# Moving the experts with few tokens out of the dense loop into gathered slots

### What is the reference?

```python
def moe(hidden_states, ...):                       # T = 4096 tokens, H = 128
    shared = silu(x @ sg_w.T) * (x @ su_w.T) @ sd_w.T
    scores = sigmoid(x @ gate_w.T) + gate_bias     # E = 64 experts, G = 8 groups
    group_scores = scores.reshape(T, G, E // G).max(axis=-1)
    _, sel_groups = top_k(group_scores, TG)        # TG = 4
    masked_scores = scores * mask                  # 0 outside the chosen groups
    topk_w, topk_i = top_k(masked_scores, K)       # K = 6
    topk_w = topk_w / (topk_w.sum(axis=-1, keepdims=True) + 1e-08)
    comb = zeros((T, E)).at[arange(T)[:, None], topk_i].add(topk_w)
    h = silu(einsum('th,eih->eti', x, eg_w)) * einsum('th,eih->eti', x, eu_w)   # i = 64
    routed = einsum('eti,ehi,te->th', h, ed_w, comb)
    return shared + routed

sa, ca, ga, sb, cb, gb = (silu(c) @ wmod) in six parts; |ga|, |gb| raised to at least 0.25
h = layernorm(x) * (1 + ca) + sa
x = x + ga * attention(h, Wk, Wq, Wv)              # causal, one head, 16 batches of 256 rows
h = layernorm(x) * (1 + cb) + sb
x = x + gb * moe(h)                                # everything float32
```

### What does the change do?

The tokens of each expert are counted (a product of ones with the mask of the chosen experts), and the experts that got any are ranked by their count. Of the ten lowest, those up to rank 8 whose counts add up to at most 512, and those of rank 9 and 10 whose counts add up to at most 1024, are called rare and leave the list of dense experts. A row of 704 floats for every token (normalised row, combine weights, the three modulation vectors of its batch, residual row) is written to a table in DRAM during the attention stage, and the residual rows also to a second array. The rare experts' tokens get slots, 512 for the first eight experts and 512 for the last two; VectorE and TensorE compute the slots and their inverse in pass 0, GpSimd gathers the rows of the table into 8 blocks of 128 slots in passes 1 and 2, and between pass 2 and pass 3 six units (five pairs of experts on 512 slots, the last pair also on the other 512) are computed with plain fp32 products. The result, gated and added to the residual row, is scattered back to the second array, from which the residual is loaded again before the output. There are now four static passes, a loop of two passes per turn that runs at least once, one more pass, and the last pass.

```diff
...
-LIST = E + 2
-MAX_LOOPS = (LIST - 2) // 4
+STATIC_PASSES, TAIL_PASSES = 4, 2
+FIXED = 2 * (STATIC_PASSES + TAIL_PASSES)
+MAX_LOOPS = -(-(E + 2 - FIXED) // 4)
+LIST = FIXED + 4 * MAX_LOOPS
...
+SLOTS = 2 * CT
+SB_ = SLOTS // P
+RARE1, RARE = 8, 10
+RPAIRS = RARE // 2
+RUNITS = RPAIRS + 1
...
+            def store_x2(c):
+                sp.wait_ge(x2_done, c + 1)
+                sp.dma_start(tab_v[:, tiles(c), ROW_X2:ROW_X2 + D], x_all[:, tiles(c), :]).then_inc(tab_x2_out, 16)
+                sp.dma_start(x2_v[:, tiles(c), :], x_all[:, tiles(c), :]).then_inc(x2_out, 16)
+                for b in range(BPC * c, BPC * (c + 1)):
+                    sp.dma_start(tab[SEQ * b:SEQ * (b + 1), ROW_CB:ROW_CB + 3 * D],
+                                 mod_dram[b:b + 1, :].broadcast_to([SEQ, 3 * D])).then_inc(tab_mod_out, 16)
+            def store_xn(c):
+                sp.wait_ge(xn_done[1], c + 1)
+                sp.dma_start(tab_v[:, tiles(c), ROW_XN:ROW_XN + D], xn[1][:]).then_inc(tab_xn_out, 16)
+            def store_comb_rows(c):
+                sp.wait_ge(comb_done, c + 1)
+                sp.dma_start(tab_v[:, tiles(c), ROW_COMB:ROW_COMB + E], comb[:]).then_inc(tab_comb_out, 16)
...
+            for i in range(NC_ + 2):
+                if i < NC_:
+                    store_x2(i)
+                if i == 3:
+                    sp.wait_ge(acc_zero, 1)
+                    sp.dma_start(tab[TOKENS:TOKENS + P, :], acc[:, FP32_STEPS * CT:FP32_STEPS * CT + ROW]
+                                 ).then_inc(pad_rows_out, 16)
+                if 1 <= i <= NC_:
+                    store_xn(i - 1)
+                if i >= 3:
+                    store_comb_rows(i - 3)
+                    store_comb(i - 3)
...
+            def load_rare_comb(h):
+                w = slice(CT * h, CT * (h + 1))
+                sp.wait_ge(rare_combT_done, h + 1)
+                sp.dma_start(rare_dram[0:E, w], rare_combT[h]).then_inc(rare_comb_out[h], 16)
+                sp.wait_ge(rare_comb_out[h], 16)
+                sp.wait_ge(rare_zero_out, 16)
+                for r in range(RARE if h == 0 else 2):
+                    r = r if h == 0 else RARE - 2 + r
+                    e, k, half = sp.value_load(rare_list[0:1, r:r + 1], min_val=0, max_val=E), r // 2, INTER * (r % 2)
+                    sp.dma_start(rare_b[k][h][half:half + INTER, :],
+                                 rare_dram[bass.ds(e, 1), w].broadcast_to([INTER, CT])).then_inc(rare_b_in[h], 16)
...
+            load_rare_weights()
+            load_pass(2, 1)
+            load_pass(3, 0)
+            load_rare_comb(0)
+            load_rare_comb(1)
+            last = sp.value_load(ends[0:1, 0:1], min_val=STATIC_PASSES + 2, max_val=STATIC_PASSES + 2 * MAX_LOOPS)
+            with sp.Fori(STATIC_PASSES, last, 2) as q:
                 load_pass(q, 1)
                 load_pass(q + 1, 0)
             load_pass(last, 1)
+            load_pass(last + 1, 0)
+            sp.wait_ge(scattered, 16 * SB_)
+            for c in range(NC_):
+                sp.dma_start(x_all[:, tiles(c), :], x2_v[:, tiles(c), :]).then_inc(x_in[c], 16)
...
+                    if isinstance(at, int) and at == NC_ and c >= 2:
+                        gather(c - 2)
+                    if isinstance(at, int) and at == 2 * NC_ and c < 2:
+                        gather(NC_ - 2 + c)
+                    if isinstance(at, int) and at == 3 * NC_:
+                        if c == 4 or c == 5:
+                            rare_result(c - 4)
+                        if c >= 5:
+                            scatter(c - 5)
+                    if in_tail and c < SB_ - 3:
+                        scatter(c + 3)
...
+                nc.gpsimd.indirect_dma_start(out=rows[b], out_offset=None, in_=tab,
+                                             in_offset=bass.IndirectOffsetOnAxis(ap=index[:, b:b + 1], axis=0)
+                                             ).then_inc(gathered[b // 4], 16)
...
+            def rare_weight(j):
+                if j == 0:
+                    pool.wait_ge(rare_b_in[0], 16 * RARE)
+                if j == RPAIRS:
+                    pool.wait_ge(rare_b_in[1], 32)
+                pool.wait_ge(rare_silu, j + 1)
+                nc.gpsimd.tensor_tensor(weighted[j % 2][:], silu[j % 2][:], rare_b[min(j, RPAIRS - 1)][j // RPAIRS],
+                                        ALU.mult).then_inc(rare_weighted, 1)
...
+            def scatter(b):
+                pool.wait_ge(rare_y, b + 1)
+                wait(pool, scattered, 16 * b)
+                nc.gpsimd.indirect_dma_start(out=x2_dram,
+                                             out_offset=bass.IndirectOffsetOnAxis(ap=index[:, b:b + 1], axis=0),
+                                             in_=rows[b][:, 0:D], in_offset=None).then_inc(scattered, 16)
...
+                wait(act_e, tab_xn_out, 16 * c)
...
+                if q == 1 and c == 0:
+                    pe.wait_ge(hot_done, 1)
+                    for t in range(NT):
+                        ins = nc.tensor.matmul(index_ps, hot_low[:, t, :], hot_high[:, t, :, :].rearrange("p k w -> p (k w)"),
+                                               start=t == 0, stop=t == NT - 1)
+                    ins.then_inc(index_mm, 1)
...
+                if q == 2 and c in (1, 6):
+                    h = (c - 1) // 5
+                    pe.wait_ge(rare_h, h + 1)
+                    for k in range(TPC):
+                        ins = nc.tensor.transpose(rare_ps[h][:, k * P:(k + 1) * P], rows[TPC * h + k][:, 0:D], ident[:])
+                    ins.then_inc(rareT_mm, 1)
+                if q == 2 and c in (2, 7):
+                    h = (c - 2) // 5
+                    pe.wait_ge(rareT_done, h + 1)
+                    for k in range(TPC):
+                        ins = nc.tensor.transpose(rare_ps[h][0:E, k * P:(k + 1) * P],
+                                                  rows[TPC * h + k][:, ROW_COMB:ROW_COMB + E], ident[:])
+                    ins.then_inc(rare_combT_mm, 1)
...
+            def rare_gate_up(j):
+                k, h = min(j, RPAIRS - 1), j // RPAIRS
+                if j == 0:
+                    pe.wait_ge(rare_w_in, 32 * RARE)
+                pe.wait_ge(rareT_done, h + 1)
+                if j < 2:
+                    pe.wait_ge(hidden_done, steps(2 * NC_, NC_ - 2 + j))
+                else:
+                    pe.wait_ge(rare_hidden, j - 1)
+                nc.tensor.matmul(gate_ps[j % 2][:], gu_r[k][:, 0, :], rareT[h], start=True,
+                                 stop=True).then_inc(rare_gate_mm, 1)
+                nc.tensor.matmul(up_ps[j % 2][:], gu_r[k][:, 1, :], rareT[h], start=True, stop=True).then_inc(rare_up_mm, 1)
+            def rare_down(j):
+                k, h = min(j, RPAIRS - 1), j // RPAIRS
+                pe.wait_ge(rare_hidden, j + 1)
+                if j in (0, RPAIRS):
+                    pe.wait_ge(rare_combT_done, h + 1)
+                nc.tensor.matmul(rare_ps[h][:], wd_r[k], hidden_r[j % 2], start=j in (0, RPAIRS),
+                                 stop=j >= RPAIRS - 1).then_inc(rare_down_mm, 1)
...
+            expert_pass(2 * NC_, 1)
+            for j in range(RUNITS):
+                rare_gate_up(j)
+                if j > 0:
+                    rare_down(j - 1)
+            expert_pass(3 * NC_, 0)
+            last = pe.value_load(ends[0:1, 1:2], min_val=(STATIC_PASSES + 2) * NC_,
+                                 max_val=(STATIC_PASSES + 2 * MAX_LOOPS) * NC_)
+            with pe.Fori(STATIC_PASSES * NC_, last, 2 * NC_) as at:
                 expert_pass(at, 1)
                 expert_pass(at + NC_, 0)
+            expert_pass(last, 1)
+            last = last + NC_
...
+            def rare_tables(q, c):
+                wide = [P, NT, RW]
+                if q == 0 and c == 0:
+                    dve.wait_ge(code_copied, 1)
+                    v.tensor_scalar(rare_list[:], rare_list_ps, float(E), None, ALU.add).then_inc(rare_known, 1)
+                    v.tensor_tensor(chosen[:], chosen[:], code_row[:].unsqueeze(1).broadcast_to([P, NT, E]),
+                                    ALU.mult).then_inc(member_step, 1)
+                if q == 0 and c == 1:
+                    dve.wait_ge(member_step, 1)
+                    v.tensor_reduce(member[:], chosen[:], AX_X, ALU.max).then_inc(member_step, 1)
...
+                if q == 0 and c == 6:
+                    dve.wait_ge(hot_step, 5)
+                    v.tensor_tensor(hot_high[:, :, 0, :], high_no[:].unsqueeze(2).broadcast_to(wide),
+                                    place_w[:].unsqueeze(1).broadcast_to(wide), ALU.is_equal).then_inc(hot_step, 1)
+                    v.tensor_tensor(hot_low[:], low_no[:].unsqueeze(2).broadcast_to(wide),
+                                    place_no[:, 0:RW].unsqueeze(1).broadcast_to(wide), ALU.is_equal).then_inc(hot_step, 1)
+                if q == 0 and c == 7:
+                    dve.wait_ge(hot_step, 7)
```

(178 more changed lines are left out.)

308 lines of the change are left out of this document (265 added, 43 removed).

### What did one profiled run look like?

How to read it: one execution, slowest core, us unless ns; L and a number is a source line. 1 busy time by engine, 2 the same in 40 slices (tenths; PEclk the granted TensorE clock), 3 DMA queues, 4 the chain that set the end, 5 groups by cost and what they waited for, 6 DMA issues and landing times.

```text
span 364.3 us, 6276 instructions
## 1 busy us (share of the span) xinstructions
PE 330.8 (91%) x1623; PEld 251.5 (69%) x1623; DVE 311.0 (85%) x872; ACT 214.9 (59%) x452; POOL 222.1 (61%) x226
## 2 busy tenths in 40 slices
PE   8778868888668999999999999999999999999993
PEld 4567657776555667777777777777777777777661
DVE  3776799997796579999999999999999999999564
ACT  1355877666757756565665656565656656565441
POOL 3122366554474568685868777686858687877440
PEclk9999999999969999999999999999999999999998
DMA  4470000000001689192939476674939393855034
GB/s 130 129 186 0 3 1 14 17 1 18 14 16 30 149 162 211 34 216 57 213 76 184 102 150 136 116 169 83 196 56 226 80 198 77 175 113 117 0 104 130
DMA packets 24598, 37.26 MB, mean 102 GB/s; under 512 B 9968, under 2 KB 20352, under 8 KB 21248
## 3 DMA queue, kind: packets, MB, share of 16 engines
q1 hardware_dynamic: 24576, 37.00, 46.4%
HBM read 33.82 MB, written 3.17 MB: 102 GB/s over the span
## 4 chain that ended last, share of the span: by engine, by line
POOL 37%; issue 24%; PE 14%; ACT 11%; DVE 8%; DMA 3%; POOLq 1%; SPq 0%; ACTq 0%; DVEq 0%
POOL weighted L483 29%; ACT xn L521 3%; POOL wd_lo L493 2%; POOL gu_lo L491 2%; DVE hidden L1054 2%; ACT hid_hi L599 2%; ACT probs L548 2%; PE bank L805 2%; PE bank L763 2%; POOL gu_lo L489 2%; PE bank L689 1%; DMA ga_all<-ga_dram 1%; POOL rstd L420 1%; DMA x_all<-x 1%; PE bank L709 1%
## 5 line engine op out<-in xcount | busy, mean ns | idle before, releaser
L483 POOL TENSOR_TENSOR weighted<-silu,comb_b 128x512 f32<-128x512 f32 x104 | 135.4, 1302 | 58.9 <-ACT silu L584 58.7
L584 ACT ACTIVATE silu<-bank 128x512 f32<-128x512 f32 x112 | 67.0, 598 | 46.3 <-PE bank L787 45.9
L785 PE MATMUL bank<-h_hi,gu_lo 128*128 128x512 f32 x224 | 93.4, 417 | 0.3 <-issue 0.2
L1059 DVE TENSOR_TENSOR hid_lo<-hidden,hid_hi 128x512 fp32r<-128x512 f32 x98 | 81.6, 833 | 11.0 <-ACT hid_hi L599 3.2
L786 PE MATMUL bank<-h_lo,gu_hi 128*128 128x512 f32 x224 | 88.7, 396 | 0.0
L787 PE MATMUL bank<-h_hi,gu_hi 128*128 128x512 f32 x224 | 88.6, 395 | 0.0
L599 ACT CAST hid_hi<-hidden 128x512 fp32r<-128x512 f32 x98 | 61.0, 622 | 46.1 <-DVE hidden L1054 45.7
L1054 DVE TENSOR_TENSOR hidden<-bank,weighted 128x512 f32<-128x512 f32 x104 | 70.6, 679 | 6.9 <-POOL weighted L483 6.7
L1066 DVE TENSOR_TENSOR acc<-bank,acc 128x512 f32<-128x512 f32 x106 | 71.5, 675 | 0.1
L785 PEld LDWEIGHTS bank<-h_hi,gu_lo 128*128 128x128 f32 x224 | 42.2, 188 | 24.5 <-DVE hidden L1054 12.9
L787 PEld LDWEIGHTS bank<-h_hi,gu_hi 128*128 128x128 f32 x224 | 42.2, 188 | 10.2
(11 more groups left out here) (168 smaller groups left out, 484.4 us busy)
## 6 DMA issues: line engine op xcount, KB each, us to landing
comb_b<-comb_dram SPq DMA_DIRECT2D x52, 512.0 KB, 6.9
x_all<-x SPq DMA_DIRECT2D x8, 256.0 KB, 6.7
out<-y SPq DMA_DIRECT2D x8, 256.0 KB, 2.3
gu_raw<-w_gu SPq DMA_DIRECT2D x28, 64.0 KB, 4.0
comb_dram<-combT SPq DMA_DIRECT2D x8, 128.0 KB, 2.3
wd_raw<-w_down SPq DMA_DIRECT2D x26, 32.0 KB, 3.2
ga_all<-ga_dram SPq DMA_DIRECT2D x1, 768.0 KB, 6.3
wmod_sb<-wmod SPq DMA_DIRECT2D x1, 384.0 KB, 3.4
```

The lines of the kernel that those rows point to most:

```text
L483: nc.gpsimd.tensor_tensor(weighted[c % 2][:], silu[c % 2][:], comb_b[u][:, chunk_cols(c)], ALU.mult).then_inc(weighted_done, 1)
L584: nc.scalar.activation(silu[c % 2][:], gate_ps[c % 2][:], ACT.Silu).then_inc(silu_done, 1)
L785: nc.tensor.matmul(dst[:], gu_lo[u][:, half, :], hi, start=True, stop=False)
L1059: v.tensor_tensor(hid_lo[c % 2][:], hidden[c % 2][:], hid_hi[c % 2][:], ALU.subtract).then_inc(low_done, 1)
```

### How fast was the old version?

| what | value |
|---|---|
| time, median of 3 runs (lowest to highest) | 368.44 us (365.36 to 370.01) |
| time of the profiled execution, and its span | 366.13 us, 364.3 us |
| granted TensorE clock, mean | 0.986 of full speed |
| busy share: PE, VectorE (DVE), ScalarE (ACT), GpSimd (POOL) | 91%, 85%, 59%, 61% |
| moved by DMA | 37.26 MB, 102 GB/s over the span |
| chain that ended last, largest shares | GpSimd 37%, issue 24%, PE 14%, ScalarE 11%, VectorE 8% |

### What was expected?

The prediction saw TensorE busy 20.00 us in 20 in the dense passes, VectorE 18.95. From 368 us it took 84 us for five passes and added 66 us of new work: 350 us, between 333 and 376.

### Faster or slower?

The kernel now needs 4.4% more time.

The changed kernel takes 383.5 us (median of 4 runs, 381.87 to 386.62) against 367.66 us before the change (median of 4 runs); the ratio is 1.044, with a 95% interval of 1.039 to 1.049. It is slower, where 350 us was forecast. The profiled execution took 382.32 us, with a span of 380.5 us and a mean granted clock of 0.907 (before: 366.13 us, 364.3 us, 0.986).

What follows compares the result with a forecast made beforehand.

Steps and rivals of the forecast that it cites:

- The saving: Dense passes: 16 or fewer experts stay dense, 8 passes of 13; five fewer at 16.85 us remove 84 us.
- the price of the added work: Whole kernel: everything the change adds, mostly on the path, together 66 us.
- Attention stage: Ahead of the experts: ScalarE and GpSimd wait for stores before refilling single buffers, about 9 us over eight chunks.
- Ranking: Ranking of the experts adds 1 us.
- the slot tables in pass 0: VectorE, with only 1 us in 20 free, computes them and lengthens pass 0 by about 9 us.
- Rare units: Six units of three plain fp32 products at 1.05 us each: 19 us, with filling and draining 23 us.
- The wait for the rare combine weights: Rare units' weights can be loaded only behind two dense passes' 2 MB: 4 us of waiting.
- Gathers, scatters, transposes and copies: Passes 1 to 3 and the tail: about 20 us together; GpSimd, for gathers and scatters, has 5 us in 20 free.
- The rival: From the experiments: added work and bytes themselves cost the 100 us, and transfer order is of no account; no chance given.
- the other side: Too few experts fit the slots, a second loop runs, only three passes go: 383 us; slower overall was given 0.16.

### Why was the prediction wrong?

The saving was forecast rightly: the experts fit the slots, 8 passes of 13 are left, and 84.3 us went, against 84 us forecast. The step that failed is the price of the added work, 66 us by the prediction and 100 us in the trace. Above all it is the term for gathers, scatters, transposes and copies, priced by GpSimd's free time; besides it, two waits for small transfers were put too low.

- **Attention stage, 9 us forecast, 13.8 us measured.** The mechanism was named: ScalarE and GpSimd wait for stores before they refill their single buffers. It was a matter of order, not of bytes. The store of the normalised rows was issued right behind 1.28 MB for the next chunk and landed in 7.7 us. With it and the combine rows issued first it landed in 2.3 us, the normalisations took no longer than before the change (69.7 against 69.3 us), and the kernel took 372.2 us, not 383.5. The last chunk was overlooked: there residual and normalisation lie close together (from 95.94 to 100.64 us in the trace before), and the last two normalisations came 10.0 us apart, not 6.3.
- **Ranking, 1 us forecast, 2.2 us measured, and the slot tables in pass 0, 9 us forecast, 10.1 us measured.** Both were close.
- **Rare units, 23 us forecast, 17.6 us measured.** The products were priced at 1.05 us, the length of one record in the trace before; but they overlap, and follow each other every 0.86 us. Four of the eighteen also ran before this stage and one behind it. The first three of the others came 1.7 to 1.9 us apart, at a lower clock.
- **The wait for the rare combine weights, 4 us forecast, 11.9 us measured.** Transfers behind 2 MB were named as the reason, but the size was wrong: a store of 128 KB landed in 9.0 us behind the 2 MB, and then SyncE issued ten loads in 12 us, which the prediction had not counted. With the store issued ahead of the 2 MB it landed in 2.29 us, and the wait was 5.0 us, with a second one of 2 to 3 us at the last unit.
- **Gathers, scatters, transposes and copies, 20 us forecast, 44.9 us measured** (14.9 in pass 1, 9.4 in pass 2, 8.5 in pass 3, 1.2 in the two after it, 11.7 in the pass before the last, less 0.8 in the last). This is the term that failed most. It was priced by the free time of GpSimd, 5 us in 20, as if the new work could fill gaps. But many of the new steps wait for one on another engine, and dense work that stands behind the waiting step in the program waits as well. The order of transfers accounts for 5 of the 44.9 us, in the pass before the last; some 40 us stay with the orders changed, twice the forecast.

Four lines from the waits of the changed kernel show that point (us in total, times, longest). The first two are of 140 to 190 us, passes 0 and 1, the others of 190 to 225 and 220 to 265 us, in pass 2:

```profile
PEld bank L1145 <- DVE tier_in L1497: 5.2, 1, 5.2
...
PE bank L1154 <- DVE hot_high L1524: 5.1, 1, 5.1
...
PEld bank L1161 <- DVE x_all L1542: 3.8, 1, 3.8
...
PEld bank L1161 <- DVE y_both L1550: 3.3, 1, 3.3
```

TensorE, the engine that bounded the passes, stopped 5 us at each of two points for a small product of the slot tables, and 3.8 and 3.3 us ahead of the transposes of gathered rows, which wait for VectorE. With three groups of small transfers issued ahead of large ones (the normalised and combine rows, the rare combine weights, the scatters) the kernel took 358.9 us. With the slots fixed and the tables left out as well it took 347.1 us: 11.8 us for tables of which the prediction saw only VectorE's work in pass 0.

The gathers on GpSimd also go with slower dense steps beside them. From the changed kernel's timeline:

```profile
193.43 0.99 POOL L725 DMA_INDIRECT x_all<-tab,index  x1 [0.16 <-issue]
194.25 2.04 DVE L1467 TENSOR_TENSOR hid_lo<-hidden,hid_hi 128x512 fp32r<-128x512 f32 x1
194.44 1.30 POOL L691 TENSOR_TENSOR weighted<-silu,comb_b 128x512 f32<-128x512 f32 x1
195.69 0.91 POOL L699 TENSOR_TENSOR gu_lo<-gu_raw,gu_hi 128x128 fp32r<-128x128 f32 x1
```

The same two steps in a pass of the kernel before:

```profile
199.29 1.30 POOL L483 TENSOR_TENSOR weighted<-silu,comb_b 128x512 f32<-128x512 f32 x1 [0.83 <-ACT silu L584]
...
200.38 0.77 DVE L1059 TENSOR_TENSOR hid_lo<-hidden,hid_hi 128x512 fp32r<-128x512 f32 x1 [0.16 <-ACT hid_hi L599]
```

Gather, weighting and split (the low part of the next weights) fill GpSimd almost without a gap in the changed kernel, 3.33 us a chunk where 2.1 us was usual. The weighting comes later behind the gather, and VectorE's low part, 0.77 us before, takes 2.04 us. In both kernels it ends 0.55 us after GpSimd's product (196.29 and 195.74 us here, 201.15 and 200.59 us before). The Trainium skill, "SBUF — State Buffer", section "Who interferes with whom", says that a VectorE instruction with two SBUF inputs contends with a GpSimd instruction that reads SBUF, and calls the lock on the ports that they share exclusive. The 0.55 us agree with that, though VectorE's record starts first here (194.25 against 194.44 us), so which of the two was issued first can't be read off. No run leaves the gathers out, so what they cost in all is not shown.

TensorE's granted clock was lower too, 0.907 on average against 0.986. The gate and up products took 428 ns on average where they took 403 ns. Over 432 of them that is some 11 us of TensorE's time, an estimate from the groups on the two pages of the profile; how much of it delayed the end, within the sizes above, no run separates. With the orders changed they still took 424 ns, so little of what the order gave back can be the clock.

**The main cause.** Five passes were saved as forecast, but 100 us were added, 34 more than forecast, and 24.6 us of the 100 came from the order of transfers alone. Small transfers that an engine stood waiting for were put behind, or beside, one or two megabytes that were needed later: the normalised and combine rows behind the residual and modulation rows, the rare combine weights and a scatter together with the next pass's combine weights. With the same work and bytes in another order the kernel took 358.9 us, 1.9% faster than before the change; as it stood it took 383.5 us, 4.4% slower. The rival, that work and bytes alone make the loss, falls with that: they leave a small gain. About 75 us of added time stay with the order changed, against 66 us forecast, and over half of it lies in the passes with the gathers, scatters, transposes and copies. Of these 75 us the slot tables are shown at 11.8 us by a run; the rest is read from the trace only.

**The forecast of the other side.** The prediction named one way to a loss: too few experts fit the slots and a second loop runs. It did not come about. That the 383 us forecast for it are close to the measured 383.5 us is chance; the loss came with 8 passes.

### What carries over to other kernels?

Work that is moved off a full engine has to be priced by the chain that it makes, step by step through engines and DRAM, not by the free time of the engines it lands on; here TensorE stopped 3 to 5 us at each of four such steps. Before a bulk transfer is added, look which small transfers are in flight in the same stretch and who waits for them, and issue those first. A fix that shows nothing in the total may still work: holding back the last pass's weights until the scatters had landed gave nothing by itself (383.4 us), but it shortened its own pass by 5 us while an untouched stage took 6 us longer. Together with the two other changes of order it gave 5.4 us. So compare stage by stage before a fix is dropped.

### What did the hardware show that was not expected?

- A store of 128 KB took 2.29 us alone and 9.0 us when issued right behind 2 MB on the same queue. The Trainium skill, "DMA: Bandwidth & Descriptors", section "Queues, rings and completion order", says that on each DMA engine descriptors are consumed in ring order; the 9.0 us agree.
- A scatter of 64 KB went out on GpSimd's own queue and still took 8.94 us, against 2.3 to 2.6 us for the others, while SyncE's queue moved 2 MB. The Trainium skill, "DMA: Bandwidth & Descriptors", section "Issuing engines are not separate DMA queues", says that transfers started by different engines run on the same 16 DMA engines and interleave; the trace agrees, and a queue of its own gave this scatter no way past the bulk.
- After TensorE had stood idle for 10.70 us ahead of the rare units, the first three fp32 products took 2.07, 1.91 and 1.87 us in the record, and the later ones 1.02 us. The mean granted clock of that stretch was 0.79, so part of it ran at 1.2 GHz and not at 2.4 GHz. With the orders changed TensorE stood idle for only 3.75 us there, and the first three still took 2.08, 1.91 and 1.91 us.
